# Small work of attention pairs moved to other units, keys first at the seam, four sum buffers

### What is the reference?

```python
x = x + L0_ffn(L0_cond(x, subjects, weights), ...)
x = x + L1_ffn(L1_cond(x, Wq, ..., block_tables, kv_lens), ...)

def L0_cond(x, subjects, weights):             # a 64x64 matrix per sequence
    return einsum('bct,bcd->bdt', x, weights[subjects])
def L0_ffn(x, ...):                            # 512 -> 1408 -> 512, weights -1, 0, 1
    g = einsum('th,ih->ti', xf, gate_w) * gate_s
    u = einsum('th,ih->ti', xf, up_w) * up_s
    return einsum('ti,hi->th', silu(g) * u, down_w) * down_s
def L1_cond(x, ...):                           # 8 heads, 4 key heads, 64 wide
    q = rope(rms(x @ Wq.T)); k = rope(rms(x @ Wk.T)); v = x @ Wv.T
    # k, v are written into the cache; each position sees the last 256 keys
    p = softmax(where(allowed, q . k_all * SCALE, -inf))
    return (p . v_all) @ Wo.T
def L1_ffn(x, ...):                            # two of 8 experts per token
    top_w, top_idx = top_k(clip(xt @ gate_w.T), 2); rw = softmax(top_w)
    weighted = (softmax(expert_atom_weights) @ atoms) * sigmoid(importance)
    # expert e = W plus weighted[e], added at the 4096 slots mask_idx
    return xt @ W.T + (per token: its two experts' slot parts, weighted by rw)
```

### What was edited?

- Start: ScalarE's queue issues x of group 0 first, then the mask lists and the expert weights. SyncE's small load of the sequence lengths (kv_i) goes behind the gate weights.
- Seam, rotation: in the last group VectorE makes some tile constants before rotate(0) instead of after layer 0. For the last tile it rotates the keys alone (rotate_keys), SyncE stores keys and values, then VectorE turns the first queries' low half, rotates the last queries (rotate_queries), and SyncE stores those.
- Seam, TensorE: the first queries and the output weight are loaded earlier (before the second last tile's store) and the queries turned before the fold; the fold is cut into two halves, the second between the scores of units 0 and 1; keys of units 0 and 1 are turned ahead of the first score, unit 1's in another bank (k_bank). The early table pieces on VectorE are spread around the first units. GpSimd's third gather waits for the whole fold.
- Pairs, VectorE: rank at the start of unit 3 (ahead of its masking), choose at its end, both table pieces and weigh in unit 2. ScalarE: both high parts in unit 2; its copies of the attention output and of y go ahead of the probability copies in unit 3, one of them behind the keys in unit 1. SyncE loads the queries before the pieces.
- Expert tiles: four z_sb buffers (two of them where the turned queries were).

```diff
+        ZB = 4
+        z_sb = [again(f"z_sb{r}", "kv_t10", (P, T), at=r * T * 4) for r in range(2)]
+        z_sb += [again(f"z_sb{2 + r}", "qT_hi", (P, T), at=r * T * 4) for r in range(2)]
...
                     dve.wait_ge(z_ps, i + 1)
-                    if i >= 2:
-                        dve.wait_ge(z_stored[i % 2], 16 * (i // 2))
+                    if i >= ZB:
+                        dve.wait_ge(z_stored[i % ZB], 16 * (i // ZB))
...
+                load_x(act, 0)
                 act.dma_start(mr_i[:, :], mask_row.rearrange("(a c) p -> a (c p)", a=8)).then_inc(mrow_loaded, 16)
                 act.dma_start(mcol_i[:, :], mask_col).then_inc(mrow_loaded, 16)
...
-                load_x(act, 0)
                 act.dma_start(sig[:, :, :], importance).then_inc(sig_loaded, 16)
...
+                        sp.wait_ge(qk_ready, KEYS_ROTATED)
+                        sp.dma_start(kv_dram[bass.ds(g * GT + j * P, P), :], kv_out[:, j % 2, :]).then_inc(kv_stored[j % 2], 16)
+                        sp.wait_ge(qk_ready, QUERIES_ROTATED)
+                        sp.dma_start(q_dram[bass.ds(g * GT + j * P, P), :], q_out[:, j % 2, :]).then_inc(q_stored[j % 2], 16)
...
+                fold(0)
+                fold(1)
+                turn_k(0)
+                turn_k(1)
+                score(0)
+                fold(2)
+                fold(3).then_inc(fold_ps, 1)
+                score(1)
...
+                def rotate_keys():
+                    heads = end_raw[:, H:NQK, :]
+                    c, s = end_angles(G)
+                    dve.wait_ge(qkv_sq, GROUPS * TPG)
+                    pstep(dve.tensor_reduce(ssum[:, 0, :], sq[:, :].rearrange("p (h d) -> p h d", d=HD), AX, ALU.add))
+                    dve.tensor_scalar(ssum[:, 1, :], ssum[:, 0, :], 1.0 / HD, EPS, ALU.mult, ALU.add).then_inc(std_arg, 1)
+                    dve.wait_ge(qkv_copied, GROUPS * TPG + 2)
+                    pstep(dve.tensor_tensor(heads, heads, nscale[:, H:NQK, :], ALU.mult))
+                    dve.wait_ge(std_ready, GROUPS * TPG)
+                    pstep(dve.reciprocal(ssum[:, 0, :], ssum[:, 2, :]))
+                    pstep(dve.tensor_tensor(heads, heads, ssum[:, 0, H:NQK].unsqueeze(2).to_broadcast([P, G, HD]), ALU.mult))
...
                         read_logits(p - 1)
+                        rank(p - 1)
...
-                    if at == 0 and p >= 2:
-                        choose(p - 2)
-                    if at == 1 and p >= 2:
-                        weigh(p - 2)
+                    if at == 2:
+                        for m in (n - 2, n):
+                            if low_item(m) < 0:
+                                early_low(AHEAD + m // 2)
+                            elif low_item(m) < LATE:
+                                low_part(low_item(m))
+                        if p >= 2:
+                            weigh(p - 2)
                     if at == 3 and p >= 1:
-                        rank(p - 1)
-                    if at % 2 == 0:
-                        if low_item(n) < 0:
-                            early_low(AHEAD + n // 2)
-                        elif low_item(n) < LATE:
-                            low_part(low_item(n))
+                        choose(p - 1)
```

200 lines of the change are left out of this document (120 added, 80 removed).

### Where does the old version spend its time?

One profiled execution on the slowest core, in us unless ns is written; L12 is line 12 of the kernel. 1 busy time (PEld: TensorE's weight loads), 2 busy tenths in 40 slices (PEclk: granted clock), 3 DMA queues, 4 the chain that ended last, 5 costly groups with the idle time before them and its releaser, 6 DMA issues.

```text
span 972.6 us, 15063 instructions
## 1 busy us (share of the span) xinstructions
PE 885.1 (91%) x4087; PEld 630.9 (65%) x4087; DVE 654.5 (67%) x1891; ACT 383.7 (39%) x869; POOL 425.0 (44%) x478
## 2 busy tenths in 40 slices
PE   5699998999899999986999999999999986999994
PEld 5688656874687478634666566656656655888773
DVE  5763699867886799596776677777766772444342
ACT  3522232223222332383654567666655631111110
POOL 4302334444354300005544555555556424666773
PEclk7599999999999999995999999999999997999998
DMA  8645444023301410344322333344333105643662
GB/s 235 242 129 202 166 194 142 1 48 84 93 1 34 136 44 1 126 163 145 102 80 81 99 97 111 100 114 126 103 95 95 51 23 164 210 144 90 123 111 32
DMA packets 66360, 105.44 MB, mean 108 GB/s; under 512 B 29811, under 2 KB 31107, under 8 KB 66158
## 3 DMA queue, kind: packets, MB, share of 16 engines
q0 software_dynamic: 30368, 50.69, 20.5%
q1 hardware_dynamic: 34974, 52.14, 16.5%
q10 hardware_dynamic: 944, 1.74, 0.6%
HBM read 91.63 MB, written 37.49 MB: 133 GB/s over the span
## 4 chain that ended last, share of the span: by engine, by line
PE 60%; DVE 11%; DMA 11%; issue 8%; POOL 5%; ACT 3%; SPq 1%; POOLq 0%; DVEq 0%; ACTq 0%
PE bank L804 15%; PE bank L938 11%; PE bank L815 8%; DMA mine<-list_dram 6%; PE bank L955 6%; PE bank L927 5%; PE bank L918 4%; PE bank L837 3%; PE bank L897 3%; POOL out_dram L2054 3%; DMA up_raw<-in_up_t 2%; DVE raw L1629 2%; PE bank L948 1%; POOL y_in L2040 1%; DVE rot_b L1636 1%
## 5 line engine op out<-in xcount | busy, mean ns | idle before, releaser
L553 POOL DMA_INDIRECT kv_t<-kv_dram,own_new x64 | 67.0, 1047 | 147.1 <-DMA kv_dram<-kv_out 114.6
L938 PE MATMUL bank<-pT,kv_t 128*128 128x256 f32 (+1 forms) x384 | 113.4, 416 | 0.0
L837 PE MATMUL bank<-wqkv,x1T 128*128 128x512 f32 x256 | 112.1, 593 | 1.3 <-ACT x1T L1109 1.3
L536 POOL DMA_INDIRECT kv_t<-in_kv_cache,own_cache x64 | 67.6, 1056 | 92.8 <-PE bank L938 73.7
L1697 DVE CUSTOM_DVE_ANT_0 prob<-bank,mask 128x320 f32<-128x320 f32 x128 | 57.8, 487 | 64.6 <-PE bank L918 58.1
L1200 ACT ACTIVATE pT<-bank 128x384 f32<-128x384 f32 x128 | 56.0, 487 | 114.0 <-PE bank L927 113.3
L1097 ACT ACTIVATE silu<-bank,gs 128x512 f32<-128x512 f32 x44 | 30.2, 690 | 157.0 <-PE bank L804 157.0
L837 PEld LDWEIGHTS bank<-wqkv,x1T 128*128 128x128 f32 x256 | 47.7, 190 | 57.4 <-issue 57.4
L938 PEld LDWEIGHTS bank<-pT,kv_t 128*128 128x128 f32 (+1 forms) x384 | 63.1, 190 | 29.5 <-issue 21.9
L804 PE MATMUL bank<-hT_hi,gate_w 128*128 128x512 f32 x176 | 72.0, 409 | 6.9 <-DVE hdn L1540 5.3
L1273 ACT ACTIVATE zT_hi<-bank 128x512 fp32r<-128x512 f32 x44 | 26.4, 599 | 127.6 <-PE bank L1035 127.6
(11 more groups left out here) (322 smaller groups left out, 2023.5 us busy)
## 6 DMA issues: line engine op xcount, KB each, us to landing
table_dram<-wexp POOLq DMA_DIRECT2D x16, 512.0 KB, 2.9
xr<-in_x SPq DMA_DIRECT2D x4, 1024.0 KB, 6.7
yx_dram<-x SPq DMA_DIRECT2D x16, 256.0 KB, 2.3
q_dram<-q_out SPq DMA_DIRECT2D x16, 256.0 KB, 2.1
kv_dram<-kv_out SPq DMA_DIRECT2D x16, 256.0 KB, 2.3
early_stage<-table_dram SPq DMA_DIRECT2D x8, 512.0 KB, 7.8
q_t<-q_dram SPq DMA_DIRECT2D x16, 256.0 KB
stage<-table_dram SPq DMA_DIRECT2D x16, 256.0 KB, 3.4
```

What stands on the lines that cost most here:

```text
L536: pool.indirect_dma_start(kv_t[q % KVB][:, c, :], None, kv_cache, bass.IndirectOffsetOnAxis(own_cache[:, at:at + 1], 0), bounds_check=POOL ...
L553: pool.indirect_dma_start(kv_t[q % KVB][0:rows, c, :], None, kv_dram, bass.IndirectOffsetOnAxis(own_new[0:rows, at:at + 1], 0), bounds_che ...
L837: mm = pe.matmul(bk(2 * (j % 2) + half), x1T[:, k, j * P:(j + 1) * P], wqkv[:, k, half * T:(half + 1) * T], start=(k == 0), stop=(k == KT ...
L938: mm = pe.matmul(bk(O_BANKS[q % 2])[:, gp * 2 * P:(gp + 1) * 2 * P], kv_t[q % KVB][0:rows, c, v:v + 2 * HD], pT[0:rows, n % 2, c, :, :].re ...
```

### How fast was the old version?

| | |
|---|---|
| median of 3 runs | 975.54 us (975.22 to 976.14) |
| the profiled execution's own time | 974.22 us |
| its span in the profile | 972.6 us |
| granted clock of TensorE, mean | 0.950 |
| TensorE busy | 885.1 us, 91% |
| VectorE busy | 654.5 us, 67% |
| GpSimd busy | 425.0 us, 44% |
| ScalarE busy | 383.7 us, 39% |
| first gate matmul of layer 0 | 45.90 us |
| first score of layer 1 | 454.11 us |
| last instruction of the expert tiles' output issued | 961.25 us |

### What was predicted before the run?

TensorE bounds the whole, idle in the loop mostly in waits before the scores. Start +2.0, loop -11.4, clock -4.8, seam -4.3 and expert tiles -4.2 sum to -22.7 us: 951.5 profiled, median 953, range 945 to 965.

### What happened to the run time?

The kernel now needs 2.6% less time.

| | before | after |
|---|---|---|
| median, us | 975.84 (975.22 to 977.94, 4 runs) | 950.62 (946.52 to 956.28, 4 runs) |
| ratio to before, 95% interval | | 0.974 (0.968 to 0.980) |
| the profiled execution's own time, us | 974.22 | 948.29 |
| its span, us | 972.6 | 946.7 |
| granted clock of TensorE, mean | 0.950 | 0.961 |

A forecast was written before the change was run, and what follows sets the result against it.

The forecast's parts named there:

- Waits of the loop: Attention loop: TensorE's 14 waits before the scores shrink to about 0.3 us each, saving 11.4 us of 15.7.
- (c): Rival: loop gives nothing, VectorE's block between units 2 and 3 overruns and clock falls stay; 969 us, chance 0.1.
- (d): Rival: same overrun as (c) with waits longer than the old ones, start at its worst; 979 us, chance 0.03.
- Clock: Attention loop: three of TensorE's four clock falls go with the shorter waits, saving 4.8 us.
- (b): Rival: the clock falls stay, only elsewhere, 4.8 us less gain; 958 us, chance 0.14.
- Right behind a wait: Attention loop: TensorE's clock falls four times, each time right behind a wait of the full size.
- Seam: Between the layers: earlier key store, turning and first score, partly taken back by the fold; saves 4.3 us.
- (e): Rival: the third gather takes most of the seam's gain; 955 us, chance 0.08.
- Start: Start of the kernel: x first delays the mask rows; first gate matmul and all behind come 2.0 us later.
- Nearer the second: 12.5: Start: x, first in line, lands between 4.5 and 15.5 us, nearer the latter, at 12.5.
- (a): Rival: mask rows overtake x or come in time, start -0.6 instead of +2.0 us; 950 us, chance 0.2.
- Expert tiles: Second half of the expert tiles: four sum buffers end VectorE's waits for writes, saving 4.2 us.

The follow-up runs named there:

- both_back: Changed kernel with choose and one table piece back at unit 0, ahead of unit 1's masking: median 978.0 us, ratio 1.002 to the kernel before.
- fold_whole: Changed kernel with the whole fold ahead of the first turning of keys, not its second half between the scores of units 0 and 1: median 952.4 us.
- old_start: Changed kernel with x of group 0 back behind the mask lists and expert weights on ScalarE's queue: median 950.8 us.
- keys_fold_old: Changed kernel with keys' low half ahead of normalizing in unit 1, whole fold first and x back in its old place: median 939.9 us, ratio 0.962.
- two_sums: Changed kernel with two sum buffers instead of four in the expert tiles: median 955.3 us.
- keys_first: Changed kernel with the keys' low half ahead of the normalizing in unit 1: median 942.8 us, ratio 0.964 to the kernel before.

### Why was the prediction right, and where it was not?

- **Waits of the loop: right.** A wait of about 0.3 us was to stay, 0.38 did; 11.4 us were to go, in 13 pairs 10.3 of idle time went. Both_back shows that choose and the piece ahead of the masking made it. What the forecast did not see is that the move went further than needed: either of the two alone could have stayed for 0 or 0.2 us a pair. That the block between units 2 and 3 fits is shown by its 0.78 us of idle; rivals (c) and (d) fell on that.
- **Clock: right in kind, sized low.** 7.4 us of busy time, 6.8 of them by the falls, not 4.8. With waits below 0.7 us, 9 of the 12 profiles have no fall in the 13 pairs and three have one; with waits above 1 us there were four before and more lost in both_back. So rival (b) fell too, as far as the loop goes. "Right behind a wait" was too strong: the falls before start 0.3, 5.2, 1.2 and 5.1 us behind the start of the last score that had waited (at 527.0, 554.3, 636.2 and 704.5 us). The Trainium skill, "TensorE: Matmul & The Clock Gate", Part 1 on the HAM clock gate, says that activity lifts the rate and that the moment differs between runs of one kernel; the trace agrees with both: 0 falls or one in like loops, and layer 0 at 386.0 or 388.3 us in two profiles of one kernel, with 3.9 and 6.4 us lost to the lower clock in it.
- **Seam: the step that failed.** "Half of the fold sits between the first two scores and takes some of it back": it and what follows took all. The store came 3.4 us sooner, as forecast; the keys' turning 1.2 us sooner behind the sum of squares, not 3.3, since it took 11.6 us from store to turning instead of "their 9.3"; the first score so came 1.8 us sooner, not 4.5, and the rest went between it and unit 8. There the third gather started 23.5 us behind the sum of squares, where the forecast had 18.4 (452.8 - 434.43) and the kernel before 19.2. fold_whole shows that the fold's place holds some 2.1 us of that stretch and 0.5 to 1.1 in all; why the keys landed later wasn't tried. TensorE's granted clock is 0.50 till some 31 us behind the sum of squares in both kernels, and rises 30.2 to 31.5 us behind it in 13 of the 14 profiles (34.3 in both_back), though the first score comes anywhere from 17.0 to 20.6. An earlier score so meets more of the lower clock, which fits, but that is argued only. Rival (e), the third gather, is shown to be a small part: six us of gather, one of unit 8.
- **Start: wrong.** The forecast priced what the edit delays and put what it brings at nothing: before, TensorE waited 5.64 us for x. "Nearer the second: 12.5": x landed at about 7 us, since it took 5.8 and not 14.3 once it was first; the lists behind it came 3.5 us later, not 8, and the slot comparison ended 4.4 us later (18.15 us), not 9.2, though the lists' matmuls took 2.9 us more, not 1.2. The order in the queue is as assumed: the lists landed 1.1 us behind x. The Trainium skill, "DMA: Bandwidth & Descriptors", section "Queues, rings and completion order", has descriptors of a ring taken in their order, and the trace agrees, by those 8.04 us; the price of the delay was mis-sized. The -2.6 us of the two profiles are no gain either: old_start and keys_fold_old, with x behind, start within 1.1 us of it. Rival (a), 950, lies nearest to the measured 950.6; its "come in time" fits what the late lists cost in the end, about nothing, but they did not overtake x, and its number is met by chance, since the seam that it counts on gave nothing.
- **Expert tiles: right.** 3.7 to 3.9 us measured, 4.2 forecast; two_sums gives 3.3 to 3.8 back.
- **What was left out.** Layer 0 is 2.5 us shorter in the profile after, at unchanged work; over the kernels it spreads from 386.0 to 390.9 us, and 3.9 to 7.8 us are lost to the lower clock in it. That and the start, 5 us, are chance in this pair of profiles. The terms that the experiments confirm are -17.7 (6.8 of it clock), -3.7 and about 0 at seam and start, some -21 us; the medians differ by 25 to 27. Where the other 4 to 6 us lie isn't shown, as the kernel before was profiled once: its other runs lie mostly below the 0.950 of its profile, but those of the changed kernel also mostly below its 0.961. That the forecast is only 2.4 us off is thus partly luck.

### What carries over to other kernels?

Ask of a late operation how much slack its engine has there before moving everything that stands ahead of it: with 1.12 us of slack, 1.3 us of work cost nothing, 1.1 us little and both 0.9 us a pair in the mean, and putting one link of the chain that then sets the pace ahead of another (keys ahead of normalizing) was worth 0.65 us more. A gain at a seam counts only at the first place where the pipeline is full again, here unit 8, not at the first score. And a kernel whose clock falls by chance must be compared by stretches of the trace, since its medians move by more than most single edits.

### What was not expected of the hardware?

- This wait cost more than the idle time that the timeline shows. The score after the values starts 1.33 us behind their start when nothing holds it, while the values' burst is shown with 1.76 us; in keys_first the two overlap. So the 0.38 us shown were 0.80 at that place (2.13 - 1.33), and 0.65 of a pair.
- 1 MB that took 14.3 us beside other loads took 5.8 us when issued first, and what landed later for it was small: the mask lists (8.04 instead of 4.55 us) and the matrices of the conditional product (6.5 instead of 3.3 us for 128 KB on SyncE's queue). The 128 KB behind it took 7.6 instead of 16.1 us, the gate weights 12.6 instead of 14.7.
- Two like operations on VectorE in one row took 0.75 us, one alone 0.42; taking one out of a chain saved 0.18 with what followed, not half.
